# Selection matmuls on 128 rows with a new order of the head, and channel mixing with stacked halves moved into place by DMAs inside SBUF

**Trace summary.** One profiled execution on the slowest core, in us unless ns is written; L12 is line 12 of the kernel. 1 busy time (PEld: TensorE's weight loads), 2 busy tenths in 40 slices (PEclk: granted clock), 3 DMA queues, 4 the chain that ended last, 5 costly groups with the idle time before them and its releaser, 6 DMA issues.

```text
span 137.3 us, 2482 instructions; the slowest of 8 cores (136.5 to 137.3 us)
## 1 busy us (share of the span) xinstructions
PE 133.2 (97%) x983; PEld 77.5 (56%) x983; DVE 89.9 (66%) x180; ACT 50.5 (37%) x85; POOL 23.5 (17%) x40
## 2 busy tenths in 40 slices
PE   6999999999999999999999999999999999999993
PEld 1567945556484656746446457456554646464562
DVE  2454999964886998998898598646570545245031
ACT  3180979586207807030953920404030103001000
POOL 3269888000020001020202022000200000000000
PEclk9999999999999999999999999999999999999999
DMA  3999999999999999709830834714053300012022
GB/s 64 216 294 295 323 287 270 281 304 288 300 343 291 275 357 269 176 4 167 226 70 0 153 69 86 130 25 149 9 88 64 136 24 0 0 45 108 0 81 76
DMA packets 6843, 21.77 MB, mean 159 GB/s; under 512 B 880, under 2 KB 1264, under 8 KB 6832
## 3 DMA queue, kind: packets, MB, share of 16 engines
q1 hardware_dynamic: 5360, 17.17, 39.9%
q0 software_dynamic: 1296, 4.33, 17.1%
q10 hardware_dynamic: 176, 0.11, 0.3%
HBM read 19.51 MB, written 2.10 MB: 157 GB/s over the span
## 4 chain that ended last, share of the span: by engine, by line
PE 81%; DVE 13%; issue 3%; ACT 1%; DVEq 0%; ACTq 0%
PE acc L859 51%; PE gat L853 7%; PE acc L883 7%; PE mix L932 4%; PE mix L915 4%; DVE w L542 3%; PE mix L1003 2%; DVE xc L724 2%; PE acc L948 2%; PE gat L948 2%; DVE act L570 1%; DVE al L585 1%; DVE xp L552 1%; ACT ah L409 1%; DVE res L662 1%
## 5 line engine op out<-in xcount | busy, mean ns | idle before, releaser
L859 PE MATMUL acc<-w,ah 128*128 128x512 f16 (+2 forms) x272 | 68.2, 367 | 0.0
L859 PE MATMUL acc<-w,al 128*128 128x512 f16 (+2 forms) x136 | 40.1, 366 | 0.0
L859 PEld LDWEIGHTS acc<-w,ah 128*128 128x128 f16 x272 | 24.6, 98 | 21.7
L542 DVE SCALAR_TENSOR_TENSOR w<-stage,w 128x1160 f16<-128x1160 f32 (+1 forms) x16 | 21.3, 1365 | 1.4 <-ACT w L394 1.4
L409 ACT ACTIVATE ah<-act 128x512 f16<-128x512 f32 x16 | 9.6, 629 | 33.4 <-DVE act L576 20.0
L859 PEld LDWEIGHTS acc<-w,al 128*128 128x128 f16 x136 | 12.7, 98 | 12.7
L394 ACT ACTIVATE w<-stage 128x1160 f16<-128x1160 f32 (+1 forms) x16 | 17.9, 1160 | 0.1
L853 PE MATMUL gat<-w,ah 128*128 128x136 f16 (+1 forms) x128 | 16.2, 223 | 0.2 <-DVE w L542 0.2
L853 PEld LDWEIGHTS gat<-w,ah 128*128 128x128 f16 x128 | 10.9, 98 | 5.5 <-DVE w L542 0.7
L915 PEld LDWEIGHTS mix<-band,xp 128*128 128x128 f16 x192 | 12.3, 105 | 1.9 <-issue 1.1
L915 PE MATMUL mix<-band,xp 128*128 128x128 f16 x192 | 12.8, 231 | 0.2 <-DVE act L570 0.2
(11 more groups left out here) (120 smaller groups left out, 139.3 us busy)
## 6 DMA issues: line engine op xcount, KB each, us to landing
stage<-w_l_dram SPq DMA_DIRECT2D x8, 580.5 KB, 11.5
stage<-w_l_dram SPq DMA_DIRECT2D x8, 580.0 KB, 11.0
res<-b_l_dram POOLq DMA_DIRECT2D x8, 512.0 KB, 6.6
res<-x_dram SPq DMA_DIRECT2D x4, 512.0 KB, 16.2
out_dram<-res SPq DMA_DIRECT2D x7, 256.0 KB, 2.5
xc<-x_conv_dram SPq DMA_DIRECT2D x3, 516.0 KB, 7.4
stage<-lora_b_dram SPq DMA_DIRECT2D x2, 512.0 KB, 5.5
xc<-x_conv_dram SPq DMA_DIRECT2D x2, 258.0 KB, 5.0
```

Of the source, the lines that this page charges most:

```text
L542: return nc.vector.scalar_tensor_tensor(out=dst, in0=full, scalar=scale, in1=high, op0=ALU.mult, op1=ALU.subtract).then_inc(done, 1)
L859: nc.tensor.matmul(sums(n, c0, c1), operand(n, a, k), w[:, k, b, c0:c1], start=(k == 0 and i == 0), stop=False)
```

**Timings so far.**

- time, median of 3 runs: 139.92 us
- the profiled execution, its own time: 139.41 us
- its span (slowest of 8 cores; all 136.5 to 137.3): 137.3 us
- TensorE busy: 133.2 us, 97%
- VectorE busy: 89.9 us, 66%
- ScalarE busy: 50.5 us, 37%
- GpSimd busy: 23.5 us, 17%
- share of TensorE in the chain that ended last: 81%
- granted TensorE clock, all 8 cores: 1.0

**Reference program.**

```python
def conv(x, c, weight, c_weight, bias):              # layer 0: grouped, 4 groups, 9 taps
    out = conv1d(x, weight, pad=4, groups=4)
    return out + einsum('nd,od->no', c, c_weight)[:, :, None] + bias[None, :, None]

def mix(x, emb, ...):                                # layer 1: weights mixed by batch
    att = softmax(gelu(gelu(emb @ W0 + b0) @ W1 + b1) @ W2 + b2)          # 8 kernels
    agg_w = einsum('bk,koi->boi', att, weight)
    return einsum('boi,bih->boh', agg_w, x) + (att @ bias_k)[:, :, None]

def ffn(x, W, b, A, B, router):                      # 1024 -> 1024, 8 experts of rank 16
    w = gate(softmax(x @ router.T))                  # layer 0: top 2; layer 1: over a threshold
    return x @ W.T + b + 2 * einsum('ter,eor,te->to', x @ A.T, B, w)

x = x + ffn0(conv(x, cond, ...))
x = x + ffn1(mix(x, cond, ...))
```

**Modification.** The selection matrix and the conv weights get 128 rows: 32 as before, 96 of zeros, written by VectorE (64 rows) and GpSimd (32). Two warm-up matmuls are taken out. The order of the splits in the head changes on ScalarE and VectorE, and one split of x goes from GpSimd to VectorE. In layer 1, `x1s` holds for each batch the 64 rows of its high half and the 64 rows of its low half together; half of the mixed weights are held twice, on both row halves. Four DMAs per tile from SBUF to SBUF move x1, and four in all the mixed weights. A tile is then mixed by 32 matmuls of 64 columns (two per batch and slice of length) in place of 24 of 128 columns; low by low is now part of the sum. `x1h` and `x1l` are one tile long, so the split of a tile waits for the DMAs of the tile ahead of it.

```diff
-        pairs = sb("pairs", [2 * CG, 2, SPAN, CH], F16)
-        sel = sb("sel", [2 * CG, P + PH - 2], F16)
+        pairs = sb("pairs", [P, 2, SPAN, CH], F16)
+        sel = sb("sel", [P, P + PH - 2], F16)
...
-        aggh = sb("aggh", [P, TILES, P], F16)
-        aggl = sb("aggl", [P, TILES, P], F16)
+        aggh = sb("aggh", [P, 2, TILES, CH], F16)
+        aggl = sb("aggl", [P, 2, TILES, CH], F16)
...
-        x1h = sb("x1h", [P, TILES, L], F16)
-        x1l = sb("x1l", [P, TILES, L], F16)
-        warm = x1l[:, TILES - 1, 0:HALF]
+        x1h = sb("x1h", [P, L], F16)
+        x1l = sb("x1l", [P, L], F16)
+        x1s = sb("x1s", [P, TILES, 2, L], F16)
+        warm = x1l[:, 0:HALF]
...
+        def batch_rows(e):
+            return slice(e * CH, (e + 1) * CH)
...
+            nc.gpsimd.memset(pairs[2 * CG:4 * CG, :, :, :], 0.0).then_inc(s_pad[0], 1)
+            pool.wait_ge(s_pad[0], 1)
             nc.gpsimd.memset(onesh[:, :], 1.0).then_inc(s_ones, 1)
...
-            split_x(0, 1)
             split_x(1, 0)
             split_x(1, 1)
...
+            def stack_x1(t):
+
+                for part, there in enumerate((s_x1h, s_x1l)):
+                    pool.wait_ge(there, t + 1)
+                    for e in range(2):
+                        pool.dma_start(x1s[batch_rows((e + part) % 2), t, e, :], (x1h, x1l)[part][batch_rows(e), :])\
+                            .then_inc(s_x1s[t], 16)
+
+            def stack_mixed():
+
+                for tab, there in ((aggh, s_aggh), (aggl, s_aggl)):
+                    for e in range(2):
+                        pool.wait_ge(there, e + 1)
+                        pool.dma_start(tab[batch_rows(1 - e), e, :, :], tab[batch_rows(e), e, :, :])\
+                            .then_inc(s_aggs, 16)
+
             def bias1(t):
-                pool.wait_ge(s_x1h, t + 1)
-                pool.wait_ge(s_x1l, t + 1)
+                stack_x1(t)
                 pool.dma_start(res[:, t, :], b_l1.partition_broadcast(P), accum_op=ALU.add).then_inc(s_x1b[t], 16)
...
             for t in range(2, TILES):
                 bias1(t - 2)
+                if t == 2:
+                    stack_mixed()
                 bias0(t)
...
             def x1_high(t):
                 act.wait_ge(s_xb[t], 16)
-                nc.scalar.activation(x1h[:, t, :], res[:, t, :], ACT.Copy).then_inc(s_x1h, 1)
+                if t:
+                    act.wait_ge(s_x1s[t - 1], 16 * 4)
+                nc.scalar.activation(x1h[:, :], res[:, t, :], ACT.Copy).then_inc(s_x1h, 1)
...
+            band_high(0)
+            band_high(1)
             split_x(0, 0)
             context_high()
-            band_high(0)
-            band_high(1)
             split_x(0, 1)
...
             nc.vector.memset(warm, 0.0).then_inc(s_warm, 1)
+            nc.vector.memset(pairs[4 * CG:P, :, :, :], 0.0).then_inc(s_pad[1], 1)
             pair_high()
             pair_low()
-            side_bias()
-            split_x(0, 0)
             band_low(0)
             band_low(1)
+            split_x(0, 0)
+            side_bias()
+            split_x(0, 1)
             context()
...
-                pe.wait_ge(s_x1h, t + 1)
-                pe.wait_ge(s_x1l, t + 1)
+                pe.wait_ge(s_x1s[t], 16 * 4)
                 if t == 0:
                     pe.wait_ge(s_aggl, 2)
+                    pe.wait_ge(s_aggs, 16 * 4)
                 for h in range(2):
                     pe.wait_ge(s_lift, 2 * (n - 1) + h + 1)
                     for j in range(h * KT // 2, (h + 1) * KT // 2):
-                        for i, (a, b) in enumerate(SPLITS):
-                            m = nc.tensor.matmul(mix[:, j * P:(j + 1) * P], (x1h, x1l)[a][:, t, j * P:(j + 1) * P],
-                                                 (aggh, aggl)[b][:, t, :], start=(i == 0), stop=(i == 2))
+                        for e in range(2):
+                            c0 = j * P + e * CH
+                            for i, part in enumerate((aggh, aggl)):
+                                m = nc.tensor.matmul(mix[:, c0:c0 + CH], x1s[:, t, e, j * P:(j + 1) * P],
+                                                     part[:, e, t, :], start=(i == 0), stop=(i == 1))
                     m.then_inc(s_fill, 1)
...
             warm_up(5)
             spread_band(0)
             spread_band(1)
-            warm_up(2)
             conv(0, (0,))
             context()
             conv(0, (1,))
             conv(1)
 
-            for n, k, i in ((0, 0, 0), (0, 0, 2), (0, 0, 1), (0, 1, 0), (0, 1, 2)):
+            for n, k, i in ((0, 0, 0), (0, 0, 2), (0, 1, 0), (0, 0, 1), (0, 1, 2)):
                 first(n, k, i)
```

More of the change, by code:

```diff
@@ L176, in adaln_ffn @@
         s_tie = sem("s_tie")
-        s_agg0 = sem("s_agg0")
+        s_aggs = sem("s_aggs")
         s_nthr = sem("s_nthr")
@@ L180, in adaln_ffn @@
         s_sel = sem("s_sel")
+        s_pad = [sem(f"s_pad{i}") for i in range(2)]
         s_pair_h = sem("s_pair_h")
@@ L224, in adaln_ffn @@
         s_x1l = sem("s_x1l")
+        s_x1s = [sem(f"s_x1s{t}") for t in range(TILES)]
         s_x1b = [sem(f"s_x1b{t}") for t in range(TILES)]
@@ L321, in _ @@
             pool.wait_ge(s_sel0, 1)
-            nc.gpsimd.affine_select(out=sel[:, :], in_=sel[:, :], compare_op=ALU.not_equal, fill=1.0,
+            nc.gpsimd.affine_select(out=sel[0:2 * CG, :], in_=sel[0:2 * CG, :], compare_op=ALU.not_equal, fill=1.0,
                                     base=PH - 2, pattern=[[-1, P + PH - 2]], channel_multiplier=PH)\
@@ L366, in _ @@
             nc.gpsimd.memset(wbs[:, :, :], 0.0).then_inc(s_wbs0, 1)
-            nc.gpsimd.memset(aggh[:, :, :], 0.0).then_inc(s_agg0, 1)
-            nc.gpsimd.memset(aggl[:, :, :], 0.0).then_inc(s_agg0, 1)
             pool.dma_start(bthr[:, :], b_thr.partition_broadcast(P)).then_inc(s_bthr, 16)
@@ L461, in mixed_high @@
                 act.wait_ge(s_agg, 1)
-                act.wait_ge(s_agg0, 2)
                 for e in range(2):
-                    nc.scalar.activation(aggh[e * CH:(e + 1) * CH, :, e * CH:(e + 1) * CH],
-                                         agg[e * CH:(e + 1) * CH, :, :], ACT.Copy, scale=S_AGG)\
-                        .then_inc(s_aggh, 1)
+                    nc.scalar.activation(aggh[batch_rows(e), e, :, :], agg[batch_rows(e), :, :], ACT.Copy,
+                                         scale=S_AGG).then_inc(s_aggh, 1)
             def bias_high():
@@ L666, in x1_low @@
                 dve.wait_ge(s_x1h, t + 1)
-                nc.vector.tensor_tensor(x1l[:, t, :], res[:, t, :], x1h[:, t, :], ALU.subtract).then_inc(s_x1l, 1)
+                if t:
+                    dve.wait_ge(s_x1s[t - 1], 16 * 4)
+                nc.vector.tensor_tensor(x1l[:, :], res[:, t, :], x1h[:, :], ALU.subtract).then_inc(s_x1l, 1)
             def add_x1(n):
@@ L732, in mixed_low @@
                 for e in range(2):
-                    low(aggl[e * CH:(e + 1) * CH, :, e * CH:(e + 1) * CH], agg[e * CH:(e + 1) * CH, :, :],
-                        aggh[e * CH:(e + 1) * CH, :, e * CH:(e + 1) * CH], S_AGG, s_aggl)
+                    low(aggl[batch_rows(e), e, :, :], agg[batch_rows(e), :, :], aggh[batch_rows(e), e, :, :],
+                        S_AGG, s_aggl)
             def pair_high():
@@ L738, in pair_high @@
                     dve.wait_ge(s_pair[i], 16)
-                nc.vector.tensor_scalar(pairs[:, 0, :, :], pair[:, :, :], S_CONV, None, ALU.mult).then_inc(s_pair_h, 1)
+                nc.vector.tensor_scalar(pairs[0:2 * CG, 0, :, :], pair[:, :, :], S_CONV, None, ALU.mult).then_inc(s_pair_h, 1)
             def pair_low():
                 dve.wait_ge(s_pair_h, 1)
-                low(pairs[:, 1, :, :], pair[:, :, :], pairs[:, 0, :, :], S_CONV, s_pair_l)
+                low(pairs[0:2 * CG, 1, :, :], pair[:, :, :], pairs[0:2 * CG, 0, :, :], S_CONV, s_pair_l)
             def band_low(b):
@@ L941, in spread_band @@
                 pe.wait_ge(s_sel, 1)
+                pe.wait_ge(s_pad[0], 1)
+                pe.wait_ge(s_pad[1], 1)
                 pe.wait_ge((s_pair_h, s_pair_l)[part], 1)
```

**Estimate beforehand.** The prediction took TensorE, busy for 97% of the span, to bound the kernel. Its sum was 139.9 - 2.0 (head) - 1.2 (mixing) = 136.7 us; it predicted 136.8 us, range 135.4 to 139.2, with 0.86 for faster.

**Outcome.** New time over old: 0.9697, so faster.

The changed kernel takes 135.80 us (median of 4 runs, 135.72 to 136.01), the kernel before 140.05 us beside it (4 runs): 4.25 us less, a ratio of 0.9697 with a 95% interval of 0.9678 to 0.9717.

A forecast was written before the change was run, and what follows sets the result against it.

The forecast's parts named there:

- Rows and the clock: Head, selection matmuls: work on 32 rows does not raise TensorE's clock, full rows do; with 128 rows the rise comes near 5 us.
- The size of the head's gain: Head: context add, first lift, second conv fill and first weight chunk all move earlier, minus 2.0 us.
- That it would last: Behind the head: VectorE, ScalarE and the loads keep their distance, so the minus 2.0 us was expected to last.
- The order of the head: Head, VectorE: two casts, two x splits and the side bias end about 10.2 us; context add starts there, not at 12.28.
- Mixing: Channel mixing: 32 matmuls of 64 columns at about 30 ns, 1.0 us per tile; minus 0.3 us, four times, minus 1.2 us.
- The rival: Mixing: weight loads set the pace, plus 1.8 us; late copies hold TensorE 1 us, no earlier rise; 142 us, slower 0.07.
- The copies cost nothing: Mixing: DMAs started by GpSimd at about 0.9 us each; first mixed weights land about 1 us before the fill, no cost.

**Why the prediction was right, and what it got wrong.**

**The main cause.** Two parts make up the 4.25 us. The larger is that the selection matmuls in the head run on 128 rows: with stacked mixing in place, the rows alone took the kernel from 138.26 to 135.84 us, 2.42 us. The smaller is stacked channel mixing, 1.95 us (140.21 to 138.26). With the rows in place, the new order of the head and the two warm-up matmuls left out brought nothing: with the old order and those matmuls back, the kernel took 135.84 us, against 135.80. The 2.42 us hold for the old order. With 32 rows the new order did start the first weight chunk earlier (at 15.9 us in the median of the cores, not 16.5), so under the new order the rows are likely worth less; no run at full clock shows by how much.

**Rows and the clock.** The prediction said that work on 32 rows does not raise TensorE's clock and full rows do, and that the rise would come near 5 us. That held. With 32 rows both selection passes took 2.3 us, the conv matmuls behind them stood 107 ns apart, the level of 1.2 GHz, and the first matmul at 2.4 GHz started at 10.6 to 12.1 us over the cores of the kernel before. With 128 rows, of which 96 are zeros, it started at 4.5 to 7.6 us, and the second pass took 1.25 us on six of eight cores. Over all eight profiled executions the rise lies at 10.4 to 13.7 us in the four with 32 rows and at 4.3 to 7.6 us in the four with 128. The forecast of 5 us stood on no row, and the moment differs by 3 us between the cores of one execution. Putting the selection matmuls back on 32 rows, with all else as in the changed kernel, brought the late rise back: the first matmul at the upper level started at 12.0 to 13.7 us, and the first weight chunk at 15.8 to 16.7 us instead of 13.6 to 14.9. The Trainium skill, TensorE: Matmul & The Clock Gate, "What's actually happening", says that the slow level is the default and that activity lifts it; the traces agree, and add that over 9 us of matmuls without a gap, from 1.20 us on, did not lift it in the kernel before, where those in the middle used 32 rows. How many rows are enough, and in which of the two operands, was not tried.

**The size of the head's gain.** Predicted 2.0 us, measured 2.42 us. The core of the profile showed less, 1.76 us, since the rise comes at another moment on each core and in each execution, and the slowest core sets the time. With stacked mixing alone the first weight chunk came at 16.17 to 16.89 us over the cores; with the rows added at 13.86 to 14.87. The transpose of step 0, 20 us further on, moved on the slowest core from 36.40 to 33.98 us, by as much as the medians differ. The split between the two parts is less firm than that looks: the kernel with stacked mixing alone has the head of before, yet its rise came at 11.6 to 13.7 us in the profiled execution and not at 10.6 to 12.1, and its first weight chunk about 0.4 us later than in the one of before.

**That it would last** because loads keep their distance was only half right. It lasted on the slowest core, but the loads are now close. In the changed kernel one core started its first weight chunk at 13.57 us and reached the transpose of step 0 at 33.58; another started 0.98 us later, at 14.55 us, and reached it at 33.55. ScalarE waited 4.2 us and 2.7 us there for weights from DRAM, against none to 1.4 us over the cores of the kernel before. On the slowest core the chain of work that ended last now runs through a weight load for 8.78 us, and on the one that started at 13.57 us it passes into such a load at 3.06 us:

```profile
3.06 11.36 DMA stage<-w_l_dram
14.41 0.02 issue
14.44 1.18 ACT w L416
```

In the kernel before, no core's chain held a weight load. So on that core a still earlier end of the head would have gained nothing; a head that ends earlier still on all cores was not tried.

**The order of the head.** The prediction built its time from the new sequence on VectorE (casts, two splits) and had the context add start near 10.2 us. It started at 9.4 to 10.7 us, so the time was fair. As a reason for the gain it failed: with the old sequence and 128 rows the add started at 9.7 to 10.7 us, even on a core where TensorE had idled 1.80 us. Nor was VectorE the last link: on six of eight cores of the changed kernel the add waited 0.44 us for TensorE's context matmuls, behind eight conv matmuls that a split of x had held up.

**Mixing.** The step was that the column count still sets the pace: 32 matmuls of 64 columns at about 30 ns, 0.3 us less per tile. It held at 29 ns, 0.93 us per tile against 1.34: 0.41 us less, because the estimate had been rounded up to 1.0 us. The rival, that loading 128 columns of weights sets the pace at 56 ns, is excluded by the same row: the 128 matmuls of the four tiles had 128 loads of 128 columns. (Added up from its own terms, 139.9 + 1.8 + 1.0 and no earlier rise, that rival gives 142.7 us, not 142.) The Trainium skill, on the same page under "Wait — 56ns, not 53.3ns?", gives the columns at 2.4 GHz plus about 2.5 ns, with a floor of about 25 ns; for 64 columns that is 29.2 ns, an estimate from its figures, and the trace agrees with 29 ns. Under "Back-to-back issue gap" it also has about 81 ns for pairs of load and matmul at 128 columns; here they stood 56 ns apart, and the measurement decides.

The term was mis-sized in the sum: 1.2 us forecast, 1.95 us measured. Four times 0.41 us is 1.64 us; 0.21 us of it came back, where the expert matmuls of the fourth step wait for their low half, which leaves 1.42 us in the span, of a span that fell by 1.5 us in the median. About 0.4 us more lies outside the span (own time minus longest span: 2.1 to 2.3 us without stacked mixing, 1.7 to 1.8 us with it), which the rows of the forecast could not show and no run here explains.

**The copies cost nothing**, as forecast. Line 394 moves the mixed weights, all of them and not half: each stands on both row halves afterwards. Issues on GpSimd and time to landing, kernel after:

```profile
L394 POOL DMA_DIRECT2D aggh<-aggh x2: 543/543/543, 64.4 to 65.0; - x2
L394 POOL DMA_DIRECT2D aggl<-aggl x2: 518/520/521, 66.0 to 66.5; - x2
...
DMA to landing us min/median/max: 1.9/2.0/2.6
```

The last is issued at 66.5 us and, at 2.6 us to landing at most, is there by 69.1; the first mixing matmul starts at 70.7, and on the slowest core no mixing matmul of the four tiles waited for a copy. An issue took 0.54 us, not the 0.9 us assumed, so the margin was 1.6 us rather than 1.

**The total.** Forecast 136.8 us, measured 135.80. The missing 1.0 us is about 0.75 us of mixing and 0.4 us of the head, by runs whose own starting point was 140.21 us and not 139.92. The time lies within the stated range, though one of the two terms measured 1.95 us where 1.2 were forecast.

**What to carry to other kernels.**

If early matmuls use few rows, look at whether TensorE is still at its lower level behind them; filling the operands up to 128 rows with zeros left the time of a matmul as it was (2.29 us for the first pass either way) and here bought 2.4 us. Where two operands' halves share one contraction, stack them on the rows instead of padding with a block diagonal: here 32 x 64 columns in 0.93 us took the place of 24 x 128 in 1.34 us, and the small SBUF copies, issued by a GpSimd that was 26% busy, held nothing up. Before moving the head further forward, check what the next supplier (here the weight loads) still has in hand.

**What the hardware showed that was not expected.**

Of 128 rows, 96 held only zeros, and the clock rose all the same (at 4.3 to 7.6 us over all executions, with 32 rows at 10.4 to 13.7 us): the rows that an instruction uses mattered, not whether they hold anything but zeros. It also stayed up through a pause: TensorE idled 1.80 us and the next 24 matmuls, though held up by data, took 1.69 us, where the lower level needs 2.77.

The time outside the span went down by about 0.4 us with stacked mixing: it was 1.73 to 1.83 us in all 27 executions with it and 2.10 to 2.33 us in all 27 without, whatever the chip and the head. Its cause stays open.
